# Two late edge stages of a four-layer graph network: pairs of turns, with one group of 12 count units for each pair

**Profiler page.** The page is one execution under the profiler, slowest core; times in us unless marked ns, Lnnn a source line. Parts: engine busy times, 40 slices in busy tenths (PEclk is TensorE's granted clock), DMA queues, the critical chain, the costliest instruction groups (busy, mean ns, idle before and its releaser), DMA issues.

```text
span 2920.9 us, 35003 instructions
## 1 busy us (share of the span) xinstructions
PE 1868.1 (64%) x11585; PEld 1516.7 (52%) x11585; DVE 1579.6 (54%) x1984; ACT 533.1 (18%) x700; POOL 2032.1 (70%) x2092
## 2 busy tenths in 40 slices
PE   3556565655555564555555555555567999989998
PEld 2444344444434342334443434343437999779997
DVE  6656666665656544656565656565564222442222
ACT  3111111111111232111212122222252000120001
POOL 2777777777777736777777777777705777467774
PEclk8777777778777777877878787888878999999999
DMA  5333333334343423443444444545415666366664
GB/s 167 101 116 101 116 111 113 120 103 128 108 128 110 134 81 114 122 135 115 145 124 147 121 154 127 159 128 160 119 40 179 196 191 201 120 202 194 205 190 133
DMA packets 226377, 398.41 MB, mean 136 GB/s; under 512 B 42248, under 2 KB 130140, under 8 KB 226276
## 3 DMA queue, kind: packets, MB, share of 16 engines
q1 hardware_dynamic: 159716, 260.72, 26.2%
q0 software_dynamic: 66560, 136.45, 18.2%
HBM read 335.20 MB, written 61.81 MB: 136 GB/s over the span
## 4 chain that ended last, share of the span: by engine, by line
POOL 57%; issue 20%; PE 16%; DVE 2%; DMA 2%; ACT 1%; SPq 1%; DVEq 0%; POOLq 0%; ACTq 0%
POOL xg L508 53%; PE psA L1171 10%; POOL xg L529 5%; PE psG L1186 3%; PE psG L1233 2%; DMA xg<-node_table,idx 1%; PE psA L1241 1%; ACT rows_h L552 0%; SPq L393 0%; PE psG L1152 0%; DVE hid L890 0%; PE psG L1263 0%; PE psA L1250 0%; DVE xp_room L703 0%; DVE rows_h L732 0%
## 5 line engine op out<-in xcount | busy, mean ns | idle before, releaser
L508 POOL DMA_INDIRECT xg<-node_table,src_all x1568 | 1541.7, 983 | 575.3 <-issue 477.4
L1152 PE MATMUL psG<-hid,xp_room 128*128 128x160 f32 x3136 | 664.6, 391 | 815.5 <-DVE hid L786 815.5
L1152 PEld LDWEIGHTS psG<-hid,xp_room 128*128 128x128 f32 x3136 | 641.4, 267 | 855.1 <-issue 855.1
L529 POOL DMA_INDIRECT xg<-node_table,idx x512 | 487.4, 952 | 279.7 <-issue 266.6
L822 DVE TENSOR_TENSOR xp_room<-xp_room,xg 128x1024 f32<-128x1024 f32 x196 | 238.1, 1215 | 697.5 <-DMA xg<-node_table,src_all 697.5
L811 DVE TENSOR_SCALAR cells<-psG,cell_all 128x1862 f16<-128x1862 int16 x528 | 584.7, 1166 | 0.0
L1137 PE MATMUL psA<-cells,xp_room 128*128 128x512 f16 x2112 | 446.2, 360 | 129.8 <-ACT count_out L562 129.8
L1171 PE MATMUL psA<-cells,xp_room 128*128 128x228 f16 x4704 | 481.7, 262 | 26.6 <-DVE xp_room L896 21.1
L1171 PEld LDWEIGHTS psA<-cells,xp_room 128*128 128x128 bf16 x4704 | 451.5, 96 | 50.7 <-issue 32.4
L1137 PEld LDWEIGHTS psA<-cells,xp_room 128*128 128x128 f16 x2112 | 200.8, 98 | 348.3 <-ACT count_out L562 159.8
L562 ACT CAST count_out<-psA 128x1862 f16<-128x1862 f32 x96 | 164.2, 1710 | 975.4 <-PE psA L1137 975.4
(11 more groups left out here) (124 smaller groups left out, 585.6 us busy)
## 6 DMA issues: line engine op xcount, KB each, us to landing
xp_room<-in_edge_attr_dram SPq DMA_DIRECT2D x98, 768.0 KB, 4.7
cells<-count_store SPq DMA_DIRECT2D x32, 1425.0 KB
count_store<-count_out SPq DMA_DIRECT2D x96, 465.5 KB, 3.5
cells<-count_store SPq DMA_DIRECT2D x32, 1368.0 KB
xp_room<-in_edge_attr_dram SPq DMA_DIRECT2D x98, 256.0 KB, 5.0
xg<-node_table,src_all POOLq DMA_INDIRECT x1568, 2.6
node_table<-rows_h SPq DMA_DIRECT2D x48, 256.0 KB, 2.4
xg<-node_table,idx POOLq DMA_INDIRECT x512, 2.6
```

What stands on the lines that cost most here:

```text
L508: nc.gpsimd.indirect_dma_start(xg[:, n % 2, u, j, :], None, table, bass.IndirectOffsetOnAxis(ap=src_all[:, s, j:j + 1], axis=0),).then_inc ...
L529: nc.gpsimd.indirect_dma_start(xg[:, 0, u, j, :], None, table, bass.IndirectOffsetOnAxis(ap=idx[:, u, j:j + 1], axis=0),).then_inc(row_gat ...
L1152: last = nc.tensor.matmul(psG[:, q, h * WIN:(h + 1) * WIN], ea[:, t, u, j, :], hot[:, q, u, j, :], start=(u == slots[0] and j == 0), stop= ...
```

**Timings so far.**

| | us |
|---|---|
| median of 3 runs (lowest, highest) | 2920.22 (2919.68, 2923.7) |
| the profiled execution: its own time, its span | 2923.1, 2920.9 |
| GpSimd (POOL) busy in the span | 2032.1 (70%) |
| TensorE (PE) busy | 1868.1 (64%) |
| VectorE (DVE) busy | 1579.6 (54%) |
| third stage: first product with counts, first product of the layer's own weights after it | 2202.86, 2532.34 |
| fourth stage: the same | 2571.01, 2892.65 |

**Computes.**

```python
def _gine_layer(x, src, dst, edge_attr, W1l, b1l, gl, bl, W2l, b2l):      # layers 0 and 1
    msg = jax.nn.relu(x[src] + edge_attr)
    agg = jax.ops.segment_sum(msg, dst, num_segments=N_NODES)
    h = (x + agg) @ W1l + b1l
    ...
def _gin_conv(x, edge_index, wA, bA, wB, bB, eps):                        # layers 2 and 3
    src, dst = (edge_index[0], edge_index[1])
    agg = jax.ops.segment_sum(x[src], dst, num_segments=x.shape[0])
    h = (1.0 + eps) * x + agg
    h = jax.nn.relu(h @ wA.T + bA) @ wB.T + bB
    return h
```

**Change tried.** One more turn is counted (34 for 33), a unit has 40 columns for 38, and the estimate that sizes the units is 0.9 for 1.2; there are 96 units still. The 15 turns left form 7 pairs and one single turn. Each pair, and the single turn, multiplies one group of 12 units (480 columns); the counts of a group lie in two half buffers, of which the second shares its memory with `hid`, which the split of the features uses as well. The load of the first counts of a stage waits for the end of the whole split. Rows are gathered into two buffers, one for each turn of a pair; the one-hot matrices lie in `rows_h`. In the diff, runs of removed lines that the section on the kernel before shows are left out, as are semaphores and helpers that count waits.

```diff
...
-SKIP = 33
+SKIP = 34
...
 COUNTED = SKIP * SLOTS
 CHUNKS = COUNTED * EPP
-CW = 38
+CW = 40
...
             degree = EDGES / (NODES * (a + b))
-            if NODES * (b * b - a * a) + 1 + 1.2 * sqrt((n + 1) * P) / degree > CW - 1:
+            if NODES * (b * b - a * a) + 1 + 0.9 * sqrt((n + 1) * P) / degree > CW - 1:
                 break
...
 KEPT_TURNS = TURNS - SKIP
-UPT = -(-UNITS // KEPT_TURNS)
-KEPT = KEPT_TURNS * UPT
+LEFT_PAIRS = KEPT_TURNS // 2
+UPG = 12
+KEPT = (LEFT_PAIRS + 1) * UPG
 RING = 3
-CELL_RING = UPT
+CELL_RING = 6
 EDGE_TURNS = 2 * TURNS
...
         first_i = sb("first_i", [1, 2, WINDOWS], I32)
         hot = hid[:, 0:2 * SLOTS * EPP * WIN].rearrange("p (q u j w) -> p q u j w", q=2, u=SLOTS, j=EPP)
-        cells = sb("cells", [P, UPT, CB], F16)
-        counts = cells
-        product = sb("product", [P, UPT, CW])
+        late_hot = rows_h[:, :, :].rearrange("p b d -> p (b d)")[:, 0:2 * SLOTS * EPP * WIN].rearrange(
+            "p (q c w) -> p q c w", q=2, w=WIN)
+        cell_room = sb("cell_room", [P, max(UPG * HALF_B * CW, CELL_RING * CB)], F16)
+        cells = cell_room[:, 0:CELL_RING * CB].rearrange("p (r c) -> p r c", c=CB)
+        counts = [cell_room[:, 0:UPG * HALF_B * CW].rearrange("p (s c) -> p s c", s=UPG),
+                  hid[:, :].bitcast(F16)[:, 0:UPG * (BLOCKS - HALF_B) * CW].rearrange("p (s c) -> p s c", s=UPG)]
+        product = sb("product", [P, UPG, CW])
         count_out = sb("count_out", [P, 2, CB], F16)
...
                         load_turn(n + RING)
+            def load_group(layer, k):
+                group = sp.snap(k * use).with_bounds(min_val=0, max_val=LEFT_PAIRS)
+                n = sp.snap(k + groups_before(layer, pairs) + 1)
+                for h, b in ((0, slice(0, HALF_B * CW)), (1, slice(HALF_B * CW, CB))):
+                    sp.wait_ge(counts_used[h], n)
+                    sp.dma_start(counts[h][:, :, :],
+                                 count_store[bass.DynSlice(group * UPG, UPG), :, b].rearrange("s p c -> p s c")
+                                 ).then_inc(counts_loaded[h], 16)
             def load_counts(layer):
...
+                sp.wait_ge(parts_ready, (layer - 1) * NSPLIT)
+                with sp.Fori(0, pairs) as k:
+                    load_group(layer, k)
+                load_group(layer, pairs)
...
+            skipped, pairs, use = load_plan(pool)
             for layer in range(2, LAYERS):
                 pool.wait_ge(table_written, 16 * GROUPS * (layer + 1))
-                before = turns_before(layer, left)
-                with pool.Fori(0, left) as k:
-                    n = pool.snap(k + before + 1)
-                    freed = pool.snap((k + before) * rounds + 1)
+                def turn(k, q):
+                    m = pool.snap(k + uses_before(layer, q, pairs))
+                    pool.wait_ge(idx_ready[q], pool.snap(k + groups_before(layer, pairs) + 1))
+                    pool.wait_ge(reduced[q], pool.snap(m * rounds + 1))
+                    pool.sem_inc(slots_opened, 1)
                     for u in range(SLOTS):
-                        pool.wait_ge(idx_ready[u], n)
-                        pool.wait_ge(reduced[u], freed)
-                        pool.sem_inc(slots_opened, 1)
                         for j in range(EPP):
                             nc.gpsimd.indirect_dma_start(
-                                xg[:, 0, u, j, :], None, table,
-                                bass.IndirectOffsetOnAxis(ap=idx[:, u, j:j + 1], axis=0),
-                            ).then_inc(row_gathered[u][j], 16)
+                                xg[:, q, u, j, :], None, table,
+                                bass.IndirectOffsetOnAxis(ap=idx[:, q, u, j:j + 1], axis=0),
+                            ).then_inc(row_gathered[q][u // len(HALVES[0])], 16)
+                with pool.Fori(0, pairs) as k:
+                    turn(k, 0)
+                    turn(k, 1)
+                turn(pairs, 0)
...
+            def first_indices(layer):
+                if layer == 2:
+                    act.wait_ge(src_ready, 2)
+                    act.copy(src_all[:, SUPERS:SUPERS + SLOTS, :],
+                             src_all[:, bass.DynSlice((skipped * SLOTS), SLOTS), :]).then_inc(src_ready, 1)
+                    act.wait_ge(src_ready, 3)
+                for q in range(2):
+                    s = act.snap((skipped + q) * SLOTS).with_bounds(min_val=0, max_val=SUPERS - SLOTS)
+                    act.copy(idx[:, q, :, :], src_all[:, bass.DynSlice(s, SLOTS), :]).then_inc(idx_ready[q], 1)
             def counted_edges(layer):
...
+                def next_indices(k, q):
+                    landed = act.snap((k + uses_before(layer, q, pairs) + 1) * (16 * EPP * len(HALVES[0])))
+                    for h in range(WINDOWS):
+                        act.wait_ge(row_gathered[q][h], landed)
+                    s = act.snap((2 * k + skipped + (q + 2)) * SLOTS).with_bounds(min_val=0, max_val=SUPERS)
+                    act.copy(idx[:, q, :, :], src_all[:, bass.DynSlice(s, SLOTS), :]).then_inc(idx_ready[q], 1)
+                def product_out(k):
+                    g = act.snap(k + groups_before(layer, pairs))
+                    act.wait_ge(counts_used[1], act.snap(g + 2))
+                    act.wait_ge(added, act.snap(k * pair_adds(rounds) + adds_before(layer, pairs, rounds) + 1))
+                    act.copy(product[:, :, :], psA[:, 0, 0:UPG * CW].rearrange("p (s c) -> p s c", s=UPG)
+                             ).then_inc(products_out, 1)
+                with act.Fori(0, pairs) as k:
+                    next_indices(k, 0)
+                    product_out(k)
+                    next_indices(k, 1)
+                product_out(pairs)
             def split_features(layer):
...
                     edges(layer)
                 else:
                     if layer == 2:
-                        skipped, left, use = load_plan(act)
+                        rounds = load_rounds(act)
+                        skipped, pairs, use = load_plan(act)
+                    first_indices(layer)
                     split_features(layer)
-                    if layer == 2:
-                        first_indices()
                     counted_edges(layer)
                 mlp(layer)
...
                     turns = (end + 1 - q) // 2
                     add_windows(q, dve.snap(rounds * turns), dve.snap(rounds * (end * WINDOWS) + (2 * layer + h) * WINDOWS))
...
+            def add_late_windows(q, uses, adds):
+                dve.wait_ge(reduced[q], dve.snap(uses + 1))
+                dve.wait_ge(firsts_ready[q], dve.snap(uses + 1))
+                dve.sem_inc(windows_opened, 1)
+                for h in range(WINDOWS):
+                    first = dve.value_load(first_i[0:1, q, h:h + 1], min_val=0, max_val=NODES)
+                    dve.wait_ge(added, dve.snap(adds + (h + 1)))
+                    window_add(psG[:, q, h * WIN:(h + 1) * WIN], first, WIN).then_inc(added, 1)
+            def late_windows(layer, k, q):
+                m = dve.snap((k + uses_before(layer, q, pairs)) * rounds)
+                a = dve.snap(k * pair_adds(rounds) + q * (rounds * WINDOWS) + adds_before(layer, pairs, rounds))
+                super0 = dve.snap((2 * k + skipped + q) * SLOTS).with_bounds(min_val=0, max_val=SUPERS - SLOTS)
+                pair0 = dve.snap((2 * k + skipped + q) * WINDOWS).with_bounds(min_val=0, max_val=PAIRED - WINDOWS)
                 with dve.Fori(0, rounds) as r:
-                    v = dve.snap(turn_rounds + r + 1)
-                    nxt = dve.snap(v + 1)
-                    nc.vector.tensor_scalar(first_i[:, 0, g:g + 1], pair_f[:, bass.DynSlice(pair0 + g, 1)],
+                    add_late_windows(q, dve.snap(m + r), dve.snap(r * WINDOWS + a))
+                    nc.vector.tensor_scalar(first_i[:, q, :], pair_f[:, bass.DynSlice(pair0, WINDOWS)],
                                             round_off[0:1, bass.DynSlice(r, 1)], float(NODES),
-                                            ALU.add, ALU.min).then_inc(firsts_ready[g], 1)
-                    dve.wait_ge(firsts_ready[g], v)
-                    dve.wait_ge(reduced[slots[-1]], v)
-                    loc = loc_all[:, bass.DynSlice(super0 + slots[0], len(slots)), :].rearrange("p s j -> p (s j)")
+                                            ALU.add, ALU.min).then_inc(firsts_ready[q], 1)
+                    loc = loc_all[:, bass.DynSlice(super0, SLOTS), :].rearrange("p s j -> p (s j)")
                     nc.vector.scalar_tensor_tensor(
-                        out=hot[:, 0, slots[0]:slots[-1] + 1, :, :].rearrange("p u j w -> p (u j) w"),
-                        in0=loc.unsqueeze(2).broadcast_to((P, len(slots) * EPP, WIN)),
+                        out=late_hot[:, q, :, :], in0=loc.unsqueeze(2).broadcast_to((P, SLOTS * EPP, WIN)),
                         scalar=round_off[:, bass.DynSlice(r, 1)],
...
```

(166 more changed lines are left out.)

10 lines of the change are left out of this document (2 added, 8 removed).

**After the run.** The edit cost 0.72% of the run time.

The changed kernel takes 2944.26 us (median of 8 runs, 2936.9 to 2946.6), the kernel before 2921.42 us in the same comparison: a ratio of 1.0072, 95% interval 1.0061 to 1.0083. It is slower by 21 us by the ratio and 22.8 us by the medians, inside the range that was forecast, but the time was not lost where the forecast put it.

| | before | after | added in this part |
|---|---|---|---|
| first product of the layer's own weights, first stage | 1071.46 | 1080.03 | +8.6 |
| the same, second stage | 2136.84 | 2158.74 | +13.3 |
| third stage, first product with counts | 2202.86 | 2243.29 | +18.5 |
| third stage, first product of the layer's own weights | 2532.34 | 2551.32 | -21.5 |
| fourth stage, first product with counts | 2571.01 | 2609.33 | +19.3 |

What follows compares the result with a forecast made beforehand. Gathers were to pace the first two stages (nothing to 3 us lost), TensorE the late ones: about 310 us a stage behind a later start, together about 13 us lost. Predicted 2932 us, range 2914 to 2946.

Steps and rivals of the forecast that it cites:

- Gathers pace the first two stages and VectorE waits for them: nothing to 3 us.: First two stages: counting costs VectorE some 80 us more, but it waits for gathers, so nothing to 3 us is lost.
- Products start 19 us later in each late stage.: Head of the late stages: first counts load after the whole split; products start near 2222 for 2202.86, 2590 for 2571.01.
- The pace passes from gathers to TensorE, and a stage's products, scatter and gaps take 310 us.: Late stages: TensorE replaces gathers (20.0 us a turn) as limit; products about 241 us, scatter 66, gaps some 3.

**Why the prediction was right in its number and wrong in its place.**

**Main cause.** Most of the loss of 21 to 23 us comes from the first two stages, where the change makes a count unit 40 columns wide instead of 38, counts one more turn and sizes the units anew. There GpSimd's gathers set the pace, one every 1.25 us, and a gather that begins while VectorE adds rows to edge features (two float32 operands, both in SBUF, 1.2 us) is held until 0.82 us after the add's end. Five or six wider compares (1.218 us for 1.166) push the add behind them from 0.47 to 0.72 us after a gather's start, so that it covers more of the next gather's start: held time behind those 94 adds rose from 39.6 to 60.3 us, over all 196 adds from 61.7 to 76.6, and the end of the second stage moved by 21.9 us. The kernel before with the width alone took 2940.38 us against 2921.66. The changed kernel with two small extra compares a turn, which push the add past the next gather's start, took 2912.92 us: 31 us less for more work. The Trainium skill, page "SBUF — State Buffer", section "Who interferes with whom", states that a VectorE instruction with two SBUF inputs contends with a GpSimd instruction that reads SBUF; the trace agrees, as the gathers, whose indices lie in SBUF, are held under the add. The same page, section "SBUF: two separate sides", says that whichever starts first has the shared ports for its whole instruction and the other fully blocks. The trace agrees only by half: the add holds the gather that begins under it, but an add that begins under a running gather lasts 1.20 to 1.26 us, hardly more than the median add's 1.22, and that gather 0.94 to 0.96, but for those few that had run for 0.123 us or less and were held for 2.03 to 2.15 us (2 before, 9 after).

**"Gathers pace the first two stages and VectorE waits for them: nothing to 3 us."** This step failed. VectorE does wait for gathers there, 697.5 us in all before and 670.5 after, and its extra compares did fit into that slack (they took 45 us more; the prediction had put the counting at some 80). But slack protects only against the length of the work. VectorE's adds also stop the engine that sets the pace, and how long depends on where in the 1.25 us they fall. The prediction had no term for that.

**"Products start 19 us later in each late stage."** Right: 18.5 us in the third and 19.3 us in the fourth, each counted from the end of the stage before it, with 12.4 us from the end of the split to the first product of the third stage and 13.0 in the fourth, where 14 was estimated. It does not all lie on the path to the end: with the first half of the counts loaded before the split's end, products began 14.7 and 17.9 us earlier, and the stages ended only 7.3 and 7.7 us earlier, because TensorE then waited for rows again.

**"The pace passes from gathers to TensorE, and a stage's products, scatter and gaps take 310 us."** TensorE did set the pace, but only with the gathers' head start: those of a pair take 40.0 us, TensorE's work for it 38.46, and the gathers begin 25 us before the products. The term was too large: products, scatter and gaps took 303 us, 238 of them the 1176 products at 0.2025 us (241 was assumed, 205 ns each) and 65 the scatter (66), with no gaps (3). With slow first products and the last additions, 4 to 5 us in both, it took from the first product with counts to the next layer's first product 308.0 and 307.6 us, where the sum had 314 and 312; before it was 329.5 and 321.6. So the third stage came out 2.9 us shorter and the fourth 5.3 us longer than before, the tail 1.7 us shorter, and the late stages cost 0.6 us where 13 were forecast.

The two errors had opposite signs: 12 us too much in the late stages, some 20 too little in the early ones. That the time fell into the range is luck and says nothing for the sum.

**What stays open.** Of the 21.9 us in the first two stages some 7 are not held time. Each gather of the kernel after, held or not, takes 3 ns more than before (median 947 ns against 944), 3 to 5 us in all, and GpSimd's pause between the two stages is 2.6 us longer (55.3 us against 52.7). These may be differences between executions: the changed kernel with its first counts loaded early has the same code in these stages, and there the median is 944 again, held time over all adds 79.6 us and the end of the second stage 16.9 us later than before. Why a few gathers that had just begun to run were held and most were not, no run shows. The 34th counted turn and the new sizes of the units were not run by themselves; by the medians 4 of the 22.8 us are left when the width alone is taken off.

**What to carry to other kernels.**

Where GpSimd's gathers set the pace, look at the longest of them and at what VectorE does when they begin: an add with two SBUF operands cost a gather up to its own length here, 1.2 us, although both engines show idle time. Such a cost depends on the phase between two engines, so 50 ns more in each compare in front cost 0.6 per cent here, and a delay of 0.7 us a turn gave back one; before a stage is called safe because an engine has slack, the rows of the engine that sets the pace should be read for stretched instructions. And when a loop is shortened on the engine that sets its pace, what another engine adds at its head is repaid only as far as the next limit allows.

**What the runs showed that was not expected.**

- A gather that is held ends 0.82 us after the add in the median, with the middle eight tenths within 0.02 us. One already running when the add begins is stretched only in its first 0.123 us, and seldom there (2 of 29 before, 9 of 51 after); one other, in the kernel before, took 1.52 us at the very start. The float16 compares from PSUM, 1.2 us each, hold no gather.
- The hold is a sawtooth in the add's start (it grows with the delay and falls back when the add passes the next gather's start): a median of 0.47 us after a gather's start cost 39.6 us, 0.72 cost 60.3, and 0.26 cost 24.5, over 94 adds. One extra compare moved the median to 1.02 us and cost no more (58.8), since part of the adds had passed the next gather's start.
